# GRU stage: the chunk's last x-addition and state difference move from VectorE to GpSimd

## The chip, the cores and the metric

The kernel runs on one core of one Trainium2 chip. The metric is the time of one execution on the device in microseconds (us), lower is better. The engines of the core are named TensorE (PE in the profile; PEld is its loading of weights), VectorE (DVE), ScalarE (ACT), GpSimd (POOL) and SyncE (SP, which here issues most DMAs).

## What is computed

Two layers are applied to `x` of shape (2, 2048, 512): a mixture of experts with a residual, and then a GRU with a residual. Only the GRU is touched by the change:

```python
def step(h, xs):
    xzt, xrt, xht = xs
    z = sigmoid(xzt + h @ U_z + vz)
    r = sigmoid(xrt + h @ U_r + vr)
    hh = tanh(xht + r * h @ U + vh)
    h_new = (1.0 - z) * h + z * hh
    return (h_new, h_new)
# x1 = x + experts(x);  out = x1 + (all states h of the GRU over x1)
```

The state `h` has 512 numbers for each of two sequences, and there are 2048 time steps. `x @ W` for all steps is known before the recurrence starts; `h @ U` is what makes it serial.

## The kernel before

The experts and the input shares `x @ W` are done in the first 1300 us or so. Then `gru` (L1067) runs the recurrence, not step by step but in chunks of 128 time steps: it starts from a guess of all states of a chunk, and repeats seven "turns" (`TURNS`, k = 0 to 6), each of which computes the gates of all 128 steps from the states of the turn before by matmuls and then puts the states together again by one scan over time. The state of step 127 of a chunk starts the next. There are 16 chunks; each has the two sequences as two streams, b = 0 and b = 1, that run one behind the other, so that one stream's matmuls lie beside the other's work on ScalarE and VectorE. Tiles are 128 partitions by 4x128 elements (512 a partition) for each stream.

Work of one turn and one stream: TensorE seeds a bank of PSUM with the input share (L1188) and adds 16 matmuls a gate (L1163); ScalarE takes sigmoid or tanh of the sums (r L1308, z L1314 or L1316, candidate L1322); VectorE makes r*h (L1420, L1423 or L1426), for TensorE's candidate sum, then 1-z (L1447, the first three turns alone), z*candidate (`gain`, L1451 or L1459) and the scan (L1392). The first three turns (k < `EXACT` = 3) work in float16, the later ones in float32, where TensorE gets only the change of h since the turn before (`steps`, L1470, L1429, L1434). Turns 1 and 6 leave the reset gate as it is. The states of turn 5 and of turn 6 lie in two different buffers (`state(b, k)`, L1111); the first of them is written again by turn 3 of the next chunk and the second by turn 4.

When a chunk's seven turns are done, three things are left, and they are done inside the turns of the next chunk:
- `add_x` (L1401): y = x_add + last states, one VectorE instruction a stream (L1405), in turn 0, after both streams' r*guess. TensorE turns y into rows in turn 1 (`turn_y`, L1168, L1266), ScalarE copies them out of PSUM (`keep_y`, L1284) and SyncE stores them (L1151).
- `changed` (L1394): change = states of turn 6 minus those of turn 5, one VectorE instruction a stream (L1398), in turn 2, after both streams' r*h. ScalarE squares and sums it in turn 5 (`square_change`, L1290).
- two copies of the last column (L1466), which start the next chunk's scans; they come right after the last scan of a stream.

After the last chunk `add_x` and `changed` run once more, at the end (L1477, L1478). A short check (`all_settled`, L1481) follows; the step-by-step version behind it runs only if the check fails, and it doesn't run here.

Each engine runs its instructions in the written order; semaphores alone tie the engines together. The order is written out by hand in `turn`, once for each engine. GpSimd has no instructions in this stage. SyncE loads `x_add` (L1141) after `y_done` of the chunk before, about 16 us into a chunk.

Of the kernel before, what the change touches and what calls it, by code (L numbers as in the profile page):

```python
# [5 lines left out]
ALU = mybir.AluOpType  # L6
# [28 lines left out]
CHUNKS = T // CH  # L35
PER_TILE = TILE // CH
TURNS = 7
EXACT = 3
# [1028 lines left out]
def gru(nc, g, out):  # L1067
# [4 lines left out]
    with ExitStack() as ctx:  # L1072
# [4 lines left out]
        share_in, guess, x_add = sb("share_in", [P, 3, KD, CH]), sb("guess_in", flat, F16), sb("x_add", flat)  # L1077
# [7 lines left out]
        change = ctx.enter_context(nc.sbuf_tensor("change", [P, B, KD, CH], F32))  # L1085
        square = ctx.enter_context(nc.sbuf_tensor("square", [P, CHECKS, B, 2, KD, CH], F16))
        y, y_rows = sb("y", flat), sb("y_rows", [P, D])
# [5 lines left out]
        share_loaded, guess_loaded, x_add_loaded = sem("share_loaded"), sem("guess_loaded"), sem("x_add_loaded")  # L1093
# [4 lines left out]
        keep_done, gain_done, h_done, h_step_done = sem("keep_done"), sem("gain_done"), sem("h_done"), sem("h_step_done")  # L1098
        begun = sem("begun")
        h_fine_done, rh_fine_done = sem("h_fine_done"), sem("rh_fine_done")  # L1100
        change_done = sem("change_done")
        squared, change_squared = [ctx.enter_context(nc.semaphore(n)) for n in ("squared", "change_squared")]
        y_done, y_turn_done, y_kept, y_stored = sem("y_done"), sem("y_turn_done"), sem("y_kept"), sem("y_stored")
# [3 lines left out]
        streams = range(B)  # L1107
        before = lambda t: t[:, :, 0:CH]
        after = lambda t: t[:, :, 1:CH + 1]

        state = lambda b, k: states[(k - EXACT) % 2][b]  # L1111
# [7 lines left out]
        def all_chunks(eng, turn):  # L1119

            for k in range(TURNS):
                turn(0, k, False)
            with eng.Fori(0, CHUNKS - 1) as c:
                for k in range(TURNS):
                    turn(c + 1, k, True)

        with nc.Block() as block:
            @block.sync
            def _(sp):
                for b in streams:  # L1130
                    sp.sem_inc(y_done[b], 1)
                    sp.sem_inc(y_stored[b], 16)
                    sp.dma_start(share_in[b][:], shares[b * CHUNKS]).then_inc(share_loaded[b], 16)
                    sp.dma_start(guess[b][:], guesses[b * CHUNKS]).then_inc(guess_loaded[b], 16)
                with sp.Fori(0, CHUNKS // PER_TILE) as i, sp.Fori(0, PER_TILE) as q:
                    c = i * PER_TILE + q

                    after_c = (c + 1) % CHUNKS
                    for b in streams:
                        sp.wait_ge(y_done[b], c + 1)  # L1140
                        sp.dma_start(x_add[b][:], g.x1_t[b * (TILES // B) + i]  # L1141
                                     [:, :, bass.ds(q * CH, CH)]).then_inc(x_add_loaded[b], 16)
                    for b in streams:
                        sp.wait_ge(h_done[b], TURNS * c + 1)
                        sp.dma_start(guess[b][:], guesses[b * CHUNKS + after_c]).then_inc(guess_loaded[b], 16)
                    for b in streams:
                        sp.wait_ge(seeded[b], 3 * (c + 1))
                        sp.dma_start(share_in[b][:], shares[b * CHUNKS + after_c]).then_inc(share_loaded[b], 16)
                    for b in streams:
                        sp.wait_ge(y_kept[b], c + 2)  # L1150
                        sp.dma_start(out[b, bass.ds(c * CH, CH), :], y_rows[b][:]).then_inc(y_stored[b], 16)  # L1151
                for b in streams:
                    sp.wait_ge(y_stored[b], 16 * (CHUNKS + 1))
                    sp.wait_ge(share_loaded[b], 16 * (CHUNKS + 1))
                    sp.wait_ge(guess_loaded[b], 16 * (CHUNKS + 1))
# [120 lines left out]
            def _(act):  # L1276
# [13 lines left out]
                def square_change(count):  # L1290
                    for b in streams:
                        act.wait_ge(change_done[b], count)
                    nc.scalar.activation(square[:, FINE, :, 0], change[:], ACT.Square,
                                         accum_out=g.left[:, FINE, bass.ds(count - 1, 1)]).then_inc(change_squared, 1)
# [84 lines left out]
                square_steps(CHUNKS - 1, EXACT + 3)  # L1379
                square_change(CHUNKS)  # L1380

            @block.vector
            def _(dve):
                for b in streams:
# [4 lines left out]
                def scan(to, keep, gain):  # L1389

                    flat = lambda t: t[:].rearrange("p k t -> p (k t)")
                    return nc.vector.tensor_tensor_scan(flat(to), flat(keep), flat(gain), 0.0, ALU.mult, ALU.add)  # L1392

                def changed(count):  # L1394

                    for b in streams:
                        dve.wait_ge(change_squared, count)
                        nc.vector.tensor_tensor(change[:, b], after(state(b, TURNS - 1)), after(state(b, TURNS - 2)),  # L1398
                                                ALU.subtract).then_inc(change_done[b], 1)

                def add_x(count):  # L1401
                    for b in streams:
                        dve.wait_ge(x_add_loaded[b], 16 * count)
                        dve.wait_ge(y_turn_done[b], count)
                        nc.vector.tensor_tensor(y[b][:], x_add[b][:], after(state(b, TURNS - 1)), ALU.add  # L1405
                                                ).then_inc(y_done[b], 1)

                def turn(c, k, followed):
                    n = c * TURNS + k
# [6 lines left out]
                    def reset_states(b, k):  # L1416
                        if k in RESETS:
                            dve.wait_ge(r_done[b], resets(c, k))
                        if k == 0:
                            nc.vector.tensor_tensor(rh16[b][:], r16[b][:], guess[b][:], ALU.mult).then_inc(rh_done[b], 1)  # L1420
                        elif k <= EXACT:
                            dve.wait_ge(h_done[b], c * TURNS + k)
                            nc.vector.tensor_tensor(rh16[b][:], r16[b][:], before(h16[b]), ALU.mult  # L1423
                                                    ).then_inc(rh_done[b], 1)
                        elif k in RESETS:
                            nc.vector.tensor_tensor(product(b, k)[:], r[b][:], before(state(b, k - 1)), ALU.mult  # L1426
                                                    ).then_inc(rh_made[b], 1)
                            dve.wait_ge(rh_made[b], c * (FINE - 1) + k - EXACT)
                            nc.vector.tensor_tensor(rh_step(b, k), product(b, k)[:],  # L1429
                                                    rh16[b][:] if k == EXACT + 1 else product(b, k - 1)[:],  # L1430
                                                    ALU.subtract).then_inc(rh_step_done[b], 1)
                        else:
                            dve.wait_ge(h_step_done[b], c * FINE + k - EXACT)
                            nc.vector.tensor_tensor(rh_step(b, k), r[b][:], h_step(b, k), ALU.mult  # L1434
                                                    ).then_inc(rh_step_done[b], 1)

                    if k in RESETS:
                        for b in streams:
                            reset_states(b, k)
                    if k == 0 and followed:  # L1440
                        add_x(c)
                    if k == EXACT - 1 and followed:
                        changed(c)
                    for b in streams:
                        if k < EXACT:
                            dve.wait_ge(z_done[b], n + 1)
# [26 lines left out]
                        if k + 1 < TURNS and k + 1 not in RESETS:  # L1473
                            reset_states(b, k + 1)

                all_chunks(dve, turn)
                add_x(CHUNKS)  # L1477
                changed(CHUNKS)  # L1478


def all_settled(nc, g):  # L1481
# [165 lines left out]
def build(nc, x, cond, router_w, router_t_w, router_bias, sw1, sw3, sw2, rw1, rw2,  # L1647
# [18 lines left out]
    with ExitStack() as ctx:  # L1666
# [37 lines left out]
        with ExitStack() as weights:  # L1704
            g.w_hi, g.w_lo = [sb(f"w_{s}", [P, 3, KD, D], F32R, weights) for s in ("hi", "lo")]
            input_shares(nc, g, w_first, w_first_loaded, (w_r, w_z, w_c), (u_r, u_z, u_c))
        gru(nc, g, out)
        all_settled(nc, g)
        step_by_step(nc, g, (u_r, u_z, u_c), out)
# [28 lines left out]
```

## Time and profile before

| | |
|---|---|
| median of 3 runs | 2155.56 us (2154.53 to 2160.21) |
| the profiled execution, its own time | 2156.12 us |
| its span in the trace | 2154.4 us |
| mean granted TensorE clock | 0.97 of full speed |
| GRU stage in the trace | about 1309 to 2151 us, 16 chunks, some 52.3 us each |

The profile is one execution. Busy shares of the whole span mix the stages; the GRU stage is read from windows of single chunks and from the instructions in order of time. In such rows the first number is the start in us from the span's start, the second the duration; "idle before" is time in which the engine had nothing to do, with what ended it.

### The profile page before, as it was taken

How to read it: one execution, taken by the hardware profiler on the slowest of the kernel's cores; microseconds unless marked ns; L12 is line 12 of the kernel's file. 1: busy time of each engine (PE TensorE's matmuls, PEld its weight loads, DVE VectorE, ACT ScalarE, POOL GpSimd, SP SyncE). 2: the span in 40 equal slices, each digit the busy share in tenths (PEclk: the TensorE clock that was granted, in tenths of full speed). 3: DMA queues.
4: the chain of work that ended last, by engine and by line, in shares of the span. 5: the costliest groups of instructions: out<-in, count | busy, mean ns of one | idle time of the engine just before them, and what ended most of it. 6: DMA issues, size and time to landing. Idle time of an engine off the chain costs nothing. (4 is left out here: it accounts for less than half of the span.)

```text
span 2154.4 us, 43149 instructions
## 1 busy us (share of the span) xinstructions
PE 1932.6 (90%) x17191; PEld 1631.1 (76%) x17191; DVE 1226.8 (57%) x2046; ACT 954.3 (44%) x1644; POOL 192.7 (9%) x246
## 2 busy tenths in 40 slices
PE   7689999999997999956998987888888899899897
PEld 3377888888886888845886866888888888888886
DVE  2632222323225555534556535888888888888887
ACT  1211110111104555531334244777777777777777
POOL 0004720000000111122222100000000000000000
PEclk9899999999998999987999998999999999999999
DMA  8778731111015444445665632111111111111111
GB/s 307 240 328 335 262 128 58 58 58 58 2 56 155 149 151 153 154 160 182 238 212 198 205 127 89 56 54 54 54 54 54 54 54 54 54 54 54 54 54 63
DMA packets 126730, 262.84 MB, mean 122 GB/s; under 512 B 26421, under 2 KB 59445, under 8 KB 118090
## 3 DMA queue, kind: packets, MB, share of 16 engines
q1 hardware_dynamic: 108106, 201.14, 27.0%
q0 software_dynamic: 18560, 60.83, 7.9%
q8 instruction: 42, 0.69, 0.1%
q14 instruction: 22, 0.18, 0.0%
HBM read 144.49 MB, written 117.44 MB: 122 GB/s over the span
## 5 line engine op out<-in xcount | busy, mean ns | idle before, releaser
L1163 PE MATMUL gate_b<-steps,u_hi 128*128 128x128 f16 x4096 | 255.0, 219 | 63.5 <-DVE steps L1470 59.3
L1163 PEld LDWEIGHTS gate_b<-steps,u_hi 128*128 128x128 f16 x4096 | 229.8, 98 | 87.8 <-DVE steps L1470 74.6
L1392 DVE TENSOR_TENSOR_SCAN h_b<-keep_b,gain_b 128x520 f32<-128x520 f32 (+1 forms) x224 | 278.2, 1242 | 15.4 <-DVE gain_b L1451 2.9
L601 DVE TENSOR_TENSOR plain<-plain,factor_s 128x512 f32<-128x512 f32 x64 | 44.0, 688 | 376.3 <-PE factor_s L528 345.0
L565 ACT ACTIVATE plain<-up_s 128x512 f32<-128x512 f32 x64 | 38.3, 598 | 454.4 <-PE up_s L528 454.4
L1163 PE MATMUL gate_b<-h_b,u_hi 128*128 128x128 f16 x2560 | 164.0, 219 | 21.8 <-DVE h_b L1392 20.0
L1163 PEld LDWEIGHTS gate_b<-h_b,u_hi 128*128 128x128 f16 x2560 | 148.5, 97 | 36.0 <-DVE h_b L1392 31.0
L1322 ACT ACTIVATE cand_b<-gate_b 128x512 f32<-128x512 f32 (+1 forms) x224 | 133.8, 598 | 81.5 <-PE gate_b L1163 79.6
L909 PE MATMUL in_bank<-in_x_hi,w_hi 128*128 128x512 f32 x384 | 156.2, 407 | 3.2 <-DVE in_x_lo L1009 3.2
L910 PE MATMUL in_bank<-in_x_lo,w_hi 128*128 128x512 f32 x384 | 153.5, 400 | 0.0
L911 PE MATMUL in_bank<-in_x_hi,w_lo 128*128 128x512 f32 x384 | 152.9, 398 | 0.0
L1163 PE MATMUL gate_b<-rh_b,u_hi 128*128 128x128 f16 x2048 | 135.9, 219 | 0.7
L1163 PEld LDWEIGHTS gate_b<-rh_b,u_hi 128*128 128x128 f16 x2048 | 116.6, 98 | 15.3 <-issue 7.0
L1188 PE MATMUL gate_b<-share_in_b,ident_r 128*128 128x512 f32 x261 | 109.6, 462 | 20.1 <-DMA share_in_b<-input_shares 20.1
L1308 ACT ACTIVATE r_b<-gate_b 128x512 f16<-128x512 f32 (+1 forms) x160 | 95.6, 597 | 58.7 <-PE gate_b L1163 58.7
L947 ACT ACTIVATE in_shares<-in_bank,gate_bias 128x512 f32<-128x512 f32 x48 | 32.8, 686 | 191.4 <-PE in_bank L911 177.5
L526 PE MATMUL up_s<-x_hi_s,shared_hi 128*128 128x512 f32 x256 | 102.8, 402 | 10.4 <-PEq L410 5.6
L768 DVE TENSOR_TENSOR rt_x_lo<-rt_x_turn,rt_x_hi 128x512 fp32r<-128x512 f32 x72 | 49.8, 692 | 106.9 <-ACT rt_x_hi L733 106.9
L1316 ACT ACTIVATE z_b<-gate_b 128x512 f32<-128x512 f32 x128 | 76.5, 598 | 73.2 <-PE gate_b L1163 73.2
L1049 DVE TENSOR_SCALAR in_shares<-in_bank,gate_bias 128x512 f32<-128x512 f32 x48 | 35.8, 746 | 126.4 <-PE in_bank L911 126.4
L1459 DVE TENSOR_TENSOR gain_b<-z_b,cand_b 128x512 f32<-128x512 f32 x128 | 88.0, 688 | 31.2 <-ACT cand_b L1322 29.5
L528 PE MATMUL up_s<-x_hi_s,shared_lo 128*128 128x512 f32 x256 | 101.7, 397 | 0.0
(225 smaller groups left out, 4256.1 us busy)
## 6 DMA issues: line engine op xcount, KB each, us to landing
share_in_b<-input_shares SPq DMA_DIRECT2D x34, 768.0 KB, 5.2
input_shares<-in_shares SPq DMA_DIRECT2D x24, 1024.0 KB, 4.0
x_sorted<-nothing_s SPq DMA_DIRECT2D x1, 18432.0 KB, 48.1
rt_x_in<-x_sorted SPq DMA_DIRECT2D x72, 256.0 KB, 2.7
routed_rows<-rt_rows POOLq DMA_DIRECT2D x72, 256.0 KB, 2.5
plain<-x_t SPq DMA_DIRECT2D x17, 1024.0 KB, 6.7
x_rows<-in_x_dram SPq DMA_DIRECT2D x10, 1024.0 KB, 8.5
x_t<-x_cols SPq DMA_DIRECT2D x8, 1024.0 KB, 10.7
```

What stands on the lines that cost most here:

```text
L526: nc.tensor.matmul(to, a_hi, b_hi, start=first and k == 0, stop=False)
L528: ins = nc.tensor.matmul(to, a_lo, b_hi, start=False, stop=last and k == len(slots) - 1)
L909: nc.tensor.matmul(to, g.w_hi[:, c, k, cut], x_hi[q][:, k, :], start=k == 0, stop=False)
L910: nc.tensor.matmul(to, g.w_hi[:, c, k, cut], x_lo[q][:, k, :], start=False, stop=False)
L911: last = nc.tensor.matmul(to, g.w_lo[:, c, k, cut], x_hi[q][:, k, :], start=False, stop=k == KD - 1)
L1163: ins = nc.tensor.matmul(to[:, m, :], weights[:, k, m * P:(m + 1) * P], columns[:, k, :], start=False, stop=m == KD - 1 and k == KD - 1, s ...
L1188: nc.tensor.matmul(bank[b][gate][:].rearrange("p k t -> p (k t)"), ident_r[:], share_in[b][:, gate].rearrange("p k t -> p (k t)").bitcast( ...
L1308: nc.scalar.activation((r16 if k <= EXACT else r)[b][:], bank[b][R][:], ACT.Sigmoid).then_inc(r_done[b], 1)
L1316: nc.scalar.activation(z[b][:], bank[b][Z][:], ACT.Sigmoid)
L1322: nc.scalar.activation((cand16 if coarse else cand)[b][:], bank[b][C][:], ACT.Tanh).then_inc(cand_done[b], 1)
L1392: return nc.vector.tensor_tensor_scan(flat(to), flat(keep), flat(gain), 0.0, ALU.mult, ALU.add)
L1459: nc.vector.tensor_tensor(after(gain[b]), z[b][:], cand[b][:], ALU.mult).then_inc(gain_done[b], 1)
```

## The change

GpSimd gets a block of its own in the stage. After the last scan of a chunk it makes both streams' y, and then both streams' `change`; VectorE loses these four instructions a chunk. VectorE waits in turn 3 until GpSimd has read the states that turns 3 and 4 write again. The other engines' programs are as before.

```diff
+            @block.gpsimd
+            def _(pool):
+                def finish(count):
+                    for b in streams:
+                        pool.wait_ge(h_done[b], TURNS * count)
+                        pool.wait_ge(x_add_loaded[b], 16 * count)
+                        pool.wait_ge(y_turn_done[b], count)
+                        nc.gpsimd.tensor_tensor(y[b][:], x_add[b][:], after(state(b, TURNS - 1)), ALU.add
+                                                ).then_inc(y_done[b], 1)
+                    for b in streams:
+                        pool.wait_ge(change_squared, count)
+                        nc.gpsimd.tensor_tensor(change[:, b], after(state(b, TURNS - 1)), after(state(b, TURNS - 2)),
+                                                ALU.subtract).then_inc(change_done[b], 1)
+                with pool.Fori(0, CHUNKS) as c:
+                    finish(c + 1)
...
-                def changed(count):
-                    for b in streams:
-                        dve.wait_ge(change_squared, count)
-                        nc.vector.tensor_tensor(change[:, b], ...
-                def add_x(count):
-                    for b in streams:
-                        dve.wait_ge(x_add_loaded[b], 16 * count)
-                        dve.wait_ge(y_turn_done[b], count)
-                        nc.vector.tensor_tensor(y[b][:], ...
...
-                    if k == 0 and followed:
-                        add_x(c)
-                    if k == EXACT - 1 and followed:
-                        changed(c)
+                    if k == EXACT and followed:
+                        for b in streams:
+                            dve.wait_ge(y_done[b], c + 1)
+                            dve.wait_ge(change_done[b], c)
...
                 all_chunks(dve, turn)
-                add_x(CHUNKS)
-                changed(CHUNKS)
```

## Rows read from the trace of the kernel before

**Rows 1.** The page: the span, and each engine's busy time, share, instructions.
```profile
span 2154.4 us, 43149 instructions
PE 1932.6 (90%) x17191; PEld 1631.1 (76%) x17191; DVE 1226.8 (57%) x2046; ACT 954.3 (44%) x1644; POOL 192.7 (9%) x246
```

**Rows 2.** Busy time in the stretch of one chunk: engines, granted clock, DMA share, GB/s.
```profile
1520.50:1572.77 52.27, 46.85 (x732) 42.93 (x730) 43.02 (x67) 38.19 (x67) 0.00 (x0) 1.00 0.16 55
```

**Rows 3.** VectorE in order of time, end of a chunk and turn 0.
```profile
1515.87 0.18 DVE L1466 CAST gain_b<-h_b 128x4 f16<-128x4 f32 x1
...
1516.22 0.69 DVE L1459 TENSOR_TENSOR gain_b<-z_b,cand_b 128x512 f32<-128x512 f32 x1
...
1518.72 0.43 DVE L1420 TENSOR_TENSOR rh_b<-r_b,guess_in_b 128x512 f16<-128x512 f16 x1 [0.25 <-ACT r_b L1308]
1519.57 0.43 DVE L1420 TENSOR_TENSOR rh_b<-r_b,guess_in_b 128x512 f16<-128x512 f16 x1 [0.43 <-ACT r_b L1308]
1519.92 1.29 DVE L1405 TENSOR_TENSOR y_b<-x_add_b,h_b 128x512 f32<-128x512 f32 x2
...
1521.32 0.42 DVE L1451 TENSOR_TENSOR gain_b<-z_b,cand_b 128x512 f16<-128x512 f16 x1
1521.94 1.24 DVE L1392 TENSOR_TENSOR_SCAN h_b<-keep_b,gain_b 128x520 f16<-128x520 f16 x1 [0.19 <-DVE gain_b L1451]
```

**Rows 4.** ScalarE and TensorE in order of time, turns 0 and 1.
```profile
1519.20 1.07 PE L1163 MATMUL gate_b<-rh_b,u_hi 128*128 128x128 f16 x16
...
1520.31 0.60 ACT L1322 ACTIVATE cand_b<-gate_b 128x512 f16<-128x512 f32 x1 [0.77 <-PE gate_b L1163]
...
1522.17 0.94 PE L1188 MATMUL gate_b<-share_in_b,ident_r 128*128 128x512 f32 x3
...
1523.24 1.09 PE L1163 MATMUL gate_b<-h_b,u_hi 128*128 128x128 f16 x16
```

**Rows 5.** All three engines in order of time, turns 2 and 3.
```profile
1533.08 1.29 DVE L1398 TENSOR_TENSOR change<-h_b 128x512 f32<-128x512 f32 x2
1533.64 0.59 ACT L1322 ACTIVATE cand_b<-gate_b 128x512 f16<-128x512 f32 x1
1534.48 0.42 DVE L1451 TENSOR_TENSOR gain_b<-z_b,cand_b 128x512 f16<-128x512 f16 x1
1536.31 3.03 PE L1163 MATMUL gate_b<-h_b,u_hi 128*128 128x128 f16 x48 [1.24 <-DVE h_b L1392]
1541.01 0.69 DVE L1459 TENSOR_TENSOR gain_b<-z_b,cand_b 128x512 f32<-128x512 f32 x1 [0.58 <-ACT cand_b L1322]
```

**Rows 6.** VectorE, turn 2 of the first chunk, which has no difference to make.
```profile
1325.73 0.43 DVE L1451 TENSOR_TENSOR gain_b<-z_b,cand_b 128x512 f16<-128x512 f16 x1 [0.89 <-ACT cand_b L1322]
```

**Rows 7.** GpSimd's groups by shape, whole execution.
```profile
L572 POOL MEMSET nothing_s<- 128x2048 f32 x1 | 1.8, 1806 | 114.0 <-POOLq L410 114.0
L79 POOL MEMSET carry<- 128x256 f32 x1 | 0.3, 307 | 0.0
L86 POOL TENSOR_SCALAR_AFFINE_SELECT ident<-ident 128x128 f32<-128x128 f32 x1 | 0.3, 294 | 0.2 <-POOL numbers L82 0.2
```

**Rows 8.** VectorE and GpSimd in order of time, in the shared expert's stage.
```profile
212.43 0.98 POOL L584 DMA_INDIRECT x_sorted<-x_moved_s,place  x1 [0.30 <-issue]
213.00 0.64 DVE L604 CAST hid_hi_s<-plain 128x512 fp32r<-128x512 f32 x1
213.67 0.69 DVE L606 TENSOR_TENSOR hid_lo_s<-plain,hid_hi_s 128x512 fp32r<-128x512 f32 x1
213.72 1.48 POOL L584 DMA_INDIRECT x_sorted<-x_moved_s,place  x1 [0.30 <-issue]
...
246.12 0.43 DVE L604 CAST hid_hi_s<-plain 128x512 fp32r<-128x512 f32 x1
```

**Rows 9.** VectorE and ScalarE at the end of the last chunk.
```profile
2145.53 1.29 DVE L1405 TENSOR_TENSOR y_b<-x_add_b,h_b 128x512 f32<-128x512 f32 x2
...
2150.15 1.04 ACT L1293 ACTIVATE square<-change 128x1024 f16<-128x1024 f32 x1
```

More of the change, by code:

```diff
@@ L1392, in scan @@
                     return nc.vector.tensor_tensor_scan(flat(to), flat(keep), flat(gain), 0.0, ALU.mult, ALU.add)
-                def changed(count):
-                    for b in streams:
-                        dve.wait_ge(change_squared, count)
-                        nc.vector.tensor_tensor(change[:, b], after(state(b, TURNS - 1)), after(state(b, TURNS - 2)),
-                                                ALU.subtract).then_inc(change_done[b], 1)
-                def add_x(count):
-                    for b in streams:
-                        dve.wait_ge(x_add_loaded[b], 16 * count)
-                        dve.wait_ge(y_turn_done[b], count)
-                        nc.vector.tensor_tensor(y[b][:], x_add[b][:], after(state(b, TURNS - 1)), ALU.add
-                                                ).then_inc(y_done[b], 1)
                 def turn(c, k, followed):
```

## The prediction

> **What bounds the kernel now.** I read the page first: TensorE is busy for 90% of the span of 2154.4 us, VectorE for 57%, GpSimd for 9% [rows 1]. These shares mix stages, so the busy time by stretches came next, over one chunk of the GRU stage. A chunk takes 52.27 us, with TensorE busy for 46.85, VectorE for 43.02, ScalarE for 38.19 and GpSimd for nothing, the TensorE clock granted in full [rows 2]. No engine is full; TensorE's missing 5.4 us are gaps in which it waits for VectorE. Then the instructions in order of time, to see what stands in the chain around the four instructions that move.
>
> Turn 0: r*guess of stream 0 starts at 1518.72 on VectorE, after 0.25 us of waiting for ScalarE [rows 3]; TensorE's matmuls on it start at 1519.20, at its end [rows 4]. So that instruction has nothing to spare. The two x-additions run from 1519.92 for 1.29 us, and z*candidate starts behind them at 1521.32, the scan at 1521.94 [rows 3]. ScalarE had the candidate ready at 1520.31 + 0.60 = 1520.91 [rows 4]. The scan ends at 1523.18, and TensorE's first matmul of turn 1 starts at 1523.24 [rows 4]. From there TensorE's gaps are closed until turn 2.
>
> Turn 2: the two differences run from 1533.08 for 1.29 us, z*candidate starts at 1534.48, and TensorE then has a gap of 1.24 us up to 1536.31, in which it waits for the scan [rows 5]. But the candidate was ready only at 1533.64 + 0.59 = 1534.23 [rows 5]. The first chunk has no difference to make, and there the same instruction stood 0.89 us idle for that candidate [rows 6].
>
> **What the removal gives.** VectorE loses 4 instructions a chunk, two pairs of 1.29 us, 2.58 in all. Most of that lay beside the wait for ScalarE.
> - Turn 0: z*candidate could start at about 1520.95 and not 1521.32: 0.37 us. What is late next is TensorE: three seeds start at 1522.17, about 0.23 each, so they are done near 1522.87, and the matmuls of 1523.24 can come 0.37 earlier at most. Both limits say 0.37.
> - Turn 2: z*candidate could start at about 1534.27 and not 1534.48: 0.21 us, and TensorE's gap shrinks by as much.
> Together 0.58 us a chunk, in the 15 chunks that follow another: 8.7 us. Six semaphore waits go, and four come in turn 3; there VectorE is idle for 0.58 us before z*candidate at 1541.01 [rows 5], which hides them. What GpSimd has to be ready with by then was due some 20 us earlier, so VectorE does not stand in these waits. If that cover were gone, everything behind them on VectorE's queue, both streams' turn 3, would stand with them.
>
> **What the addition costs.** GpSimd has no two-input elementwise row in this trace. Its memset of 2048 elements a partition takes 1806 ns and that of 256 takes 307 [rows 7], so 0.84 ns an element; for 512 elements one pass is 0.43 us. A select over 128 elements, which reads and writes, takes 294 [rows 7], that is 0.19 beyond its pass. Lower end: one pass and 0.09, 0.52 us. Upper end: three passes (two reads, one write) and 0.1, about 1.4 us. I take two reads one behind the other, 2 x 0.43 + 0.19 = 1.05 us, since both inputs must come in. Beside nothing else, four of them are 4.2 us in a chunk of 52: GpSimd never becomes the bound, and y is there long before TensorE turns it, five or more us later.
>
> The price is what it does to VectorE. In the expert stage a GpSimd indirect DMA takes 0.98 us, and one beside a two-input VectorE instruction takes 1.48; a VectorE cast beside one takes 0.64 where 0.43 is usual; the two-input one kept its 0.69 [rows 8]. So the two engines do hold each other up over SBUF, by 0.2 to 0.5 us here. These GpSimd instructions hardly read SBUF; the new ones read 1024 elements a partition. The bounds of what one costs VectorE are 0 (all of the delay falls on GpSimd) and its whole length, plus what the delay makes longer. I take its whole length for one that starts first, because the cast shows that VectorE can be the one that waits.
>
> The Trainium skill speaks against this change (SBUF — State Buffer, section on who interferes with whom): a VectorE instruction with two SBUF inputs and a GpSimd instruction that reads SBUF share one read port, and the one that issues second is blocked until the first is done. The lengthened rows fit it in kind; no row here has the pair that it names. Nearly every VectorE instruction of this stage has two SBUF inputs.
>
> Worked through a chunk's end, with 1.05 us each:
> - y of stream 0: GpSimd starts when the scan of stream 0 is done, about 1515.9, and holds to 1516.95. z*candidate of stream 1, due at 1516.22 [rows 3], starts at 1516.97: 0.75 late. The scan of stream 1 too.
> - y of stream 1: starts at about 1519.0, at that scan's end, and holds to 1520.05. r*guess of stream 0, due at 1518.72, starts at 1520.07: 1.35 late, with TensorE's matmuls on it, the candidate, and the scan, less what the removal gives. 1.35 - 0.58 = +0.77 us a chunk.
> - Two differences: between r*guess and the late candidate VectorE idles, as it did for 0.43 us before 1519.57 and as the x-additions now leave free, about 1.2 us in all after r*guess of stream 1 and 1-z; one difference fits in. The other either falls into the dense rows before the scan, 1.05 more (+1.82 a chunk), or slips to turns with idle time (+0.77). I take the middle, +1.3: 15 x 1.3 = 19.5 us.
> - The end: the last chunk's z*candidate is 0.75 late; against it, y of stream 1 is done 1.05 us after the last scan, and not at 2145.53 + 1.29 = 2146.82, about 0.5 earlier; the differences stay ahead of the square at 2150.15 [rows 9]. +0.3.
> TensorE's run from turn 0 to turn 2 is closed, so a late start is not caught up there; the gaps later are waits in the same chain and move along.
>
> By its own time of 2156.12 the sum is 2156.12 + 19.5 + 0.3 = 2175.9; the median of the runs is 0.56 lower than that execution, so 2175.
>
> The Trainium skill's figure for GpSimd's two-input addition (GPSIMD Engine Reference, section on elementwise work) is about 2.6 cycles an element, which I estimate at 1.17 us for 512. By it each op is 0.12 longer and the sum some 5 us higher, near 2180.
>
> **Rivals.**
> - *No contention that VectorE feels.* GpSimd's reads lie beside VectorE's, or GpSimd alone waits. For it: the two-input VectorE instruction that kept its 0.69 while GpSimd took 1.48 [rows 8]. Against: the cast of 0.64 in the same rows. Then the 8.7 us come, and 0.5 at the end: 2156.1 - 9.2 = 2147, against the median 2146. It decides at r*guess of stream 0: up to a delay of 0.58 us there the change is no loss.
> - *Short holds.* The instruction takes 0.52 us, or the port is shared in turns. With 0.52: z*candidate of stream 1 0.2 late, r*guess 0.2 to 0.3 late, net -0.35 a chunk, 2151; with half the hold of my forecast (r*guess 0.7 late, one difference half in the way) +0.4, 2162. Middle 2156: no change.
> - *Long holds in the dense place.* 1.4 us each: r*guess about 2.05 late, and one difference in the way: 2.05 - 0.58 + 1.4 = 2.9 a chunk, 43 us, 2199. Against it: three passes need a write that can't overlap the reads.
> - That the change doesn't do what it says I leave out: the four instructions go to another engine by name.
>
> **How the numbers follow.** What this kernel's runs can tell from no change is about 0.3%, 6.5 us: 2149 to 2162. Forecast, held for the whole instruction (2162 to 2195, likeliest 2175): 0.56. No contention (2146): 0.28. Short holds: 0.12, of which 0.02 above the bound, 0.01 below it and 0.09 within. Long holds: 0.04. Faster 0.29, same 0.09, slower 0.62. Range 2145 to 2195: it takes in the rival on the other side, and leaves out the long holds.
>
> **What would show it.** Right: in turn 0 TensorE has a new gap of more than 1 us before its r*guess matmuls; z*candidate of stream 1 in turn 6 starts 0.7 us or so later behind the scan of stream 0; VectorE's two-input rows lengthened or late beside GpSimd's; a chunk of 53.5 us. Wrong: VectorE's rows unchanged in length and spacing there, a chunk of 51.7 us, TensorE's gap in turn 2 down to about 1.0. If GpSimd's rows are far from 1.05 us, the size is off and not the direction.

## The result, and the profile after

The changed kernel takes 2183.23 us (median of 4 runs, 2182.32 to 2186.23) against 2157.89 for the kernel before in the runs beside it (4 runs): a ratio of 1.0119, 95% interval 1.0101 to 1.0137. It is slower by 25 us. The profiled execution took 2182.32 us with a span of 2180.5, 26.1 more than before.

The busy time of one chunk, from one r*guess of stream 0 to the next (stretch, its length, then the engines' busy time in the order TensorE, weight loads, VectorE, ScalarE, GpSimd; granted clock, DMA share, GB/s):

```profile
1416.43:1470.45 54.02, 46.82 (x728) 42.91 (x728) 44.57 (x64) 38.18 (x66) 5.28 (x5) 1.00 0.16 53
```

The same stretch of the kernel before:

```profile
1466.48:1518.72 52.24, 46.82 (x732) 42.92 (x729) 43.01 (x67) 38.18 (x67) 0.00 (x0) 1.00 0.17 55
```

A chunk is 1.78 us longer, and that is nearly the whole loss: from the first chunk's r*guess to the last chunk's, 15 chunks on, the two traces take 810.6 and 784.5 us, a difference of 26.1 (15 x 1.78 would be 26.7; the first chunks of a run differ a little from the later ones). What follows the last r*guess of stream 0 is another 0.9 us longer (61.8 against 60.9), and in this execution the stage happened to start 0.9 us earlier. TensorE's and ScalarE's work is the same, so the 1.78 us are gaps. VectorE has fewer instructions (64 against 67 here; four less over a whole chunk and one more at the stretch's edge) and is busy for 1.56 us longer: four instructions of 0.69 us are gone, and yet its busy time rose. GpSimd's two new groups, whole execution (lines of the changed kernel; its L1410 is the scan and L1424 the r*guess that were L1392 and L1420):

```profile
L1394 POOL TENSOR_TENSOR change<-h_b 128x512 f32<-128x512 f32 x32 | 46.7, 1476 | 0.0
L1390 POOL TENSOR_TENSOR y_b<-x_add_b,h_b 128x512 f32<-128x512 f32 x32 | 37.9, 1184 | 878.9 <-DVE h_b L1410 878.9
```

Where VectorE's time went is seen at the chunk's end. VectorE, TensorE and GpSimd in order of time, to be laid beside [rows 3] and [rows 4]:

```profile
1412.03 0.18 DVE L1471 CAST gain_b<-h_b 128x4 f16<-128x4 f32 x1
1412.11 0.17 DVE L1471 COPY gain_b<-h_b 128x4 f32<-128x4 f32 x1
1412.21 1.19 POOL L1390 TENSOR_TENSOR y_b<-x_add_b,h_b 128x512 f32<-128x512 f32 x1 [46.85 <-DVE h_b L1410]
1412.38 1.58 DVE L1464 TENSOR_TENSOR gain_b<-z_b,cand_b 128x512 f32<-128x512 f32 x1
1413.99 1.24 DVE L1410 TENSOR_TENSOR_SCAN h_b<-keep_b,gain_b 128x520 f32<-128x520 f32 x1
...
1415.31 1.18 POOL L1390 TENSOR_TENSOR y_b<-x_add_b,h_b 128x512 f32<-128x512 f32 x1 [1.91 <-DVE h_b L1410]
1415.35 1.18 DVE L1471 COPY gain_b<-h_b 128x4 f32<-128x4 f32 x1
1416.43 1.83 DVE L1424 TENSOR_TENSOR rh_b<-r_b,guess_in_b 128x512 f16<-128x512 f16 x2
1416.45 2.95 POOL L1394 TENSOR_TENSOR change<-h_b 128x512 f32<-128x512 f32 x2
1416.90 1.07 PE L1163 MATMUL gate_b<-rh_b,u_hi 128*128 128x128 f16 x16 [1.58 <-DVE rh_b L1424]
...
1418.18 1.37 DVE L1452 TENSOR_SCALAR keep_b<-z_b 128x512 f16<-128x512 f16 x1
1419.47 0.42 DVE L1456 TENSOR_TENSOR gain_b<-z_b,cand_b 128x512 f16<-128x512 f16 x1
1420.09 1.24 DVE L1410 TENSOR_TENSOR_SCAN h_b<-keep_b,gain_b 128x520 f16<-128x520 f16 x1 [0.20 <-DVE gain_b L1456]
...
1421.39 1.08 PE L1163 MATMUL gate_b<-h_b,u_hi 128*128 128x128 f16 x16 [0.58 <-DVE h_b L1410]
```

Read it by the ends. GpSimd's first addition ends at 1413.40, and z*candidate, which was issued at 1412.38 and takes 0.69 us alone, ends at 1413.96: it ran behind the addition. The second addition ends at 1416.49, and a copy of four elements a partition, 0.17 us alone, ends at 1416.53. The pair of r*guess takes 1.83 us; the longest single one is 1.49 against 0.43. 1-z takes 1.37 instead of 0.29 and ends at 1419.55, when the differences are done (1419.40). Each of GpSimd's four instructions holds up exactly one VectorE instruction. Twice a VectorE instruction was first and GpSimd waited: the differences average 1.48 us here, against 1.27 where nothing is beside them.

TensorE has a new gap of 1.58 us ahead of its matmuls on r*guess, and one of 0.58 ahead of turn 1. In turn 2 its gap went from 1.24 us [rows 5] to 1.02:

```profile
1434.23 3.03 PE L1163 MATMUL gate_b<-h_b,u_hi 128*128 128x128 f16 x48 [1.02 <-DVE h_b L1410]
```

1.58 + 0.58 - 0.22 = 1.94, less the 0.08 and 0.13 us that TensorE waited in the first two places before: 1.73 of the 1.78.

### The profile page after: what moved, and what is told of

It is laid out like the page before. It is cut to its first block and busy times, and to the rows that moved or that the text cites. A ratio compares the mean times of both kernels' runs of the same rounds, so it can differ in the third digit from the quotient of the medians.

```text
span 2180.5 us, 43244 instructions
## 1 busy us (share of the span) xinstructions
PE 1928.3 (88%) x17191; PEld 1629.0 (75%) x17191; DVE 1249.2 (57%) x1982; ACT 953.5 (44%) x1644; POOL 274.7 (13%) x310
## 5 line engine op out<-in xcount | busy, mean ns | idle before, releaser
L1410 DVE TENSOR_TENSOR_SCAN h_b<-keep_b,gain_b 128x520 f32<-128x520 f32 (+1 forms) x224 | 278.2, 1242 | 15.5 <-DVE gain_b L1456 2.9
L1390 POOL TENSOR_TENSOR y_b<-x_add_b,h_b 128x512 f32<-128x512 f32 x32 | 37.9, 1184 | 878.9 <-DVE h_b L1410 878.9
L1464 DVE TENSOR_TENSOR gain_b<-z_b,cand_b 128x512 f32<-128x512 f32 x128 | 102.2, 798 | 31.1 <-ACT cand_b L1322 29.5
L662 POOL DMA_DIRECT2D routed_rows<-rt_rows x72 | 38.9, 541 | 616.7 <-ACT rt_rows L751 616.7
```

The source lines that it names most:

```text
L1464: nc.vector.tensor_tensor(after(gain[b]), z[b][:], cand[b][:], ALU.mult).then_inc(gain_done[b], 1)
```

## Experiments

The theory H: while a GpSimd instruction that reads SBUF runs, the VectorE instruction behind it waits until it is done, and the loss is what VectorE had to do in that time. The rivals: the new waits and signals cost the time (W); GpSimd's mere presence or any access costs it; the loss goes with GpSimd's busy time and not with its place. All chunk lengths below are from one r*guess of stream 0 to the next in the trace; within a run they repeat to 0.03 us from the fourth chunk on, while the time of a whole run moves by several us from one run to the next. In the traces the stage starts anywhere between 1307.2 and 1312.1 us, which alone is 5 us.

**Signals without the work.** GpSimd waits and signals as in the changed kernel; y and the difference's buffer are set to zero once, so neither the x-addition nor the difference is computed:

```diff
-                        nc.gpsimd.tensor_tensor(y[b][:], x_add[b][:], after(state(b, TURNS - 1)), ALU.add
-                                                ).then_inc(y_done[b], 1)
+                        pool.sem_inc(y_done[b], 1)
...
+                        pool.sem_inc(change_done[b], 1)
```

> GpSimd waits and signals as in the changed kernel but makes neither y nor the difference (both are zero, so the output lacks the GRU's part and x). Theory H (GpSimd's instructions hold up VectorE): all of the loss is in the instructions' data, so what is left is the pure gain of the removal, 0.58 us in each of 15 chunks: a chunk of about 51.7 us against 52.27 before, some 8 to 9 us faster than before. Rival W (the new waits of VectorE in turn 3, or GpSimd's signalling, cost the time): still slower than before, a chunk near 54.0 us.

2146.73 us against 2156.93, ratio 0.9957 (0.9943 to 0.9971), a chunk of 51.76 us:

```profile
1468.01:1519.77 51.76, 46.71 (x732) 42.93 (x729) 40.79 (x62) 38.04 (x67) 0.00 (x0) 1.00 0.17 56
```

So rival W falls: the waits cost nothing, the removal alone gives 52.24 - 51.76 = 0.48 us a chunk, and the four instructions' own work costs 54.02 - 51.76 = 2.26. Of the 0.48, turn 2 gives 0.22 (TensorE's gap is 1.02 us here too) and turn 0 the other 0.26. The rows of turn 0 show why it isn't more:

```profile
1522.61 1.24 DVE L1414 TENSOR_TENSOR_SCAN h_b<-keep_b,gain_b 128x520 f16<-128x520 f16 x1 [0.20 <-DVE gain_b L1460]
...
1523.22 0.94 PE L1189 MATMUL gate_b<-share_in_b,ident_r 128*128 128x512 f32 x3
...
1524.00 1.09 PE L1164 MATMUL gate_b<-h_b,u_hi 128*128 128x128 f16 x16
```

The scan ends at 1523.85, which is 4.08 us after r*guess of stream 0 began at 1519.77; before, it was 1523.18 - 1518.72 = 4.46 [rows 3]. VectorE is 0.38 us earlier, but TensorE's matmuls are only 0.29 earlier (4.23 against 4.52): they start 0.15 us behind the scan's end where it was 0.06 before, and 0.78 us behind the start of their three seeds. The seeds are what is late next.

**Writes only.** GpSimd fills the two buffers with zeros and reads nothing, so again neither result is made:

```diff
-                        nc.gpsimd.tensor_tensor(y[b][:], x_add[b][:], ...
+                        nc.gpsimd.memset(y[b][:], 0.0).then_inc(y_done[b], 1)
...
+                        nc.gpsimd.memset(change[:, b], 0.0).then_inc(change_done[b], 1)
```

> GpSimd fills y and the difference with zeros (same bytes written, nothing read; the output lacks x and the GRU's part). If what blocks VectorE's two-input instructions is GpSimd's reading: z*candidate of turn 6 back at 0.69 us and r*guess at 0.43, a chunk of 51.7 to 52.0 us; only the copy and the 1-z of one input may still be lengthened, by a fill's 0.5 us or so. Rival (any access of GpSimd blocks every VectorE instruction over SBUF): each of the four costs about its own 0.5 us, z*candidate near 0.9 us, a chunk of about 52.3 us.

2148.76 us, ratio 0.9965 (0.9954 to 0.9975), a chunk of 51.77 us. VectorE and GpSimd in order of time, at the same place:

```profile
1516.38 0.52 POOL L1392 MEMSET y_b<- 128x512 f32 x1 [48.01 <-DVE h_b L1411]
1516.50 0.69 DVE L1465 TENSOR_TENSOR gain_b<-z_b,cand_b 128x512 f32<-128x512 f32 x1
```

The fill lies across the start of z*candidate, which keeps its 0.69 us. Writing alone did not hold a two-input VectorE instruction. Whether it would hold one of one input this run can't tell: the fills were over before 1-z came.

**One input.** GpSimd copies the states into y, without adding x, and the difference's buffer (zeros) onto itself:

```diff
-                        nc.gpsimd.tensor_tensor(y[b][:], x_add[b][:], ...
+                        nc.gpsimd.tensor_copy(y[b][:], after(state(b, TURNS - 1))).then_inc(y_done[b], 1)
...
+                        nc.gpsimd.tensor_copy(change[:, b], change[:, b]).then_inc(change_done[b], 1)
```

> GpSimd copies the last states into y, and the difference's buffer (zeros) onto itself: one input each, so half the reading of the changed kernel; x isn't added and the difference isn't made. If reading is what holds VectorE: z*candidate of turn 6 and the small copy are lengthened, but by what a copy lasts (0.5 to 0.7 us) less the 0.2 that it starts earlier, so about 0.3 to 0.5; a chunk of 51.8 to 52.6 us, between the fills (51.77) and the change (54.02). If one-input instructions of GpSimd don't hold VectorE: 51.8 with nothing lengthened.

2154.92 us against 2155.87, ratio 0.9995 (0.9984 to 1.0005), a chunk of 52.23 us:

```profile
1516.29 0.61 POOL L1397 COPY y_b<-h_b 128x512 f32<-128x512 f32 x1 [47.50 <-DVE h_b L1416]
1516.41 1.04 DVE L1470 TENSOR_TENSOR gain_b<-z_b,cand_b 128x512 f32<-128x512 f32 x1
```

A copy of 0.61 us holds z*candidate too, by 0.35 us where the addition of 1.18 held it by 0.89. The hold follows the reading instruction's length; holds of half the length just eat up the gain of the removal. Nor do the two engines have to read the same tile: z*candidate reads z and the candidate, GpSimd reads the states.

**Each half alone.** First the x-additions on GpSimd and the differences on VectorE in turn 2, as before; then the other way round (the differences are let go by the last scans, the x-additions are in turn 0):

```diff
-                    for b in streams:
-                        pool.wait_ge(change_squared, count)
-                        nc.gpsimd.tensor_tensor(change[:, b], ...
...
+                    if k == EXACT - 1 and followed:
+                        changed(c)
```

> Only the x-additions are on GpSimd; the differences are on VectorE in turn 2 as before. Theory H: z*candidate of stream 1 in turn 6 about 1.57 us and the copy 1.18 as in the changed kernel, TensorE's gap ahead of r*guess about 1.58; the matmuls of turn 1 without a wait of their own beyond that; no 0.22 won in turn 2. Net +1.58 - 0.37 = +1.2 us a chunk, a chunk of about 53.4, some +17 us. Rival (each half carries half of the +1.75): +0.9 a chunk, +13 us.

2174.80 us, ratio 1.0090 (1.0073 to 1.0107), a chunk of 53.52 us, +1.28. TensorE's gap ahead of r*guess is 1.61 us, z*candidate takes 1.58, the copy 1.17.

```diff
-                        nc.gpsimd.tensor_tensor(y[b][:], x_add[b][:], ...
...
+                    if k == 0 and followed:
+                        add_x(c)
```

> Only the differences are on GpSimd, at once after the last scan of stream 1; the x-additions are on VectorE in turn 0 as before. Theory H: the first difference starts behind the last scan of stream 1 and blocks the small copy for about 1.18 us and r*guess of stream 0 with it (some 1.0 us late after 0.25 of idle time), the second blocks one more instruction; against 0.22 won in turn 2: +1.0 to +1.5 a chunk, 53.3 to 53.8, some +15 to +22 us. The two halves alone then lose more together than the change does, since each meets the same dense place. Rival (loss proportional to GpSimd's busy time): 2.95 of 5.3 us, +1.0 a chunk.

2173.19 us, ratio 1.0080 (1.0063 to 1.0096), a chunk of 53.34 us, +1.10:

```profile
1519.68 0.17 DVE L1474 COPY gain_b<-h_b 128x4 f32<-128x4 f32 x1
1519.70 2.69 POOL L1390 TENSOR_TENSOR change<-h_b 128x512 f32<-128x512 f32 x2 [50.65 <-DVE h_b L1406]
1520.09 2.58 DVE L1427 TENSOR_TENSOR rh_b<-r_b,guess_in_b 128x512 f16<-128x512 f16 x2 [0.25 <-ACT r_b L1308]
```

Which VectorE instruction is held hangs on hundredths of a microsecond: here the small copy slipped past, where the theory had expected it to be held, and both r*guess paid, 2.58 us for the pair. The halves lose 1.28 + 1.10 = 2.38 us together, more than the change's 1.78, as expected. A loss in proportion to GpSimd's busy time fits the second half alone (+1.0 was its number there), but not the first (half of the loss would be +0.9, and +1.28 came) and not the sum; the next run excludes it outright.

**The same differences where VectorE is idle.** Each is let go by stream 0's r*h of turn 2 and of turn 3:

```diff
+                with pool.Fori(0, CHUNKS - 1) as c:
+                    for b in streams:
+                        pool.wait_ge(rh_done[0], (c + 1) * (EXACT + 1) + EXACT + b)
+                        change_of(b, c + 1)
+                for b in streams:
+                    change_of(b, CHUNKS)
```

> The same two differences on GpSimd as in the run with the differences alone, but each is let go by stream 0's r*h of turn 2 and of turn 3, behind which VectorE idles 1.40 and 1.51 us for ScalarE; the x-additions stay on VectorE in turn 0. Theory H (a hold that costs only what VectorE would have done meanwhile): 1.18 us fits into both idle times, so nothing is lost and the 0.2 us of turn 2 are won: a chunk near 52.05 us, 3 us faster than before, no VectorE instruction lengthened. Rival (GpSimd's arithmetic beside VectorE costs by itself, wherever it lies): about the +1.05 of the run with the differences at the chunk's end, 53.3.

2156.01 us against 2155.87, ratio 0.9998 (0.9987 to 1.0008), a chunk of 52.04 us:

```profile
1531.49 0.43 DVE L1431 TENSOR_TENSOR rh_b<-r_b,h_b 128x512 f16<-128x512 f16 x1 [0.54 <-ACT r_b L1308]
...
1532.14 1.27 POOL L1387 TENSOR_TENSOR change<-h_b 128x512 f32<-128x512 f32 x1 [43.97 <-DVE rh_b L1431]
...
1533.31 0.42 DVE L1431 TENSOR_TENSOR rh_b<-r_b,h_b 128x512 f16<-128x512 f16 x1 [1.40 <-ACT r_b L1308]
1533.65 0.29 DVE L1456 TENSOR_SCALAR keep_b<-z_b 128x512 f16<-128x512 f16 x1
```

The same work costs +1.10 us a chunk at one place and -0.20 at another: the place decides. The 3 us that follow from 15 x 0.20 do not show in the medians (by the interval it is at most 2.8 us faster, and at most 1.7 slower); the gain is read from the chunk's length alone. A part is lost at the end of the kernel: the last chunk's differences follow its last scans at once, a small copy takes 1.26 us there beside each, and the stretch behind the last r*guess of stream 0 is 63.1 us against 60.9. GpSimd's row starts 0.22 us after stream 0's r*h has ended and ends at 1533.41, 0.1 after the start of stream 1's r*h, which kept its 0.42 us; the place is just wide enough.

**No GpSimd: VectorE's own order.** The gain of the removal needs only that the four instructions lie where VectorE idles. VectorE makes the x-additions between the two r*h of turn 2, the differences between those of turn 3. TensorE's transposes must then go behind turn 2, and ScalarE's copies of them into turn 4:

```diff
                     if k in RESETS:
                         for b in streams:
                             reset_states(b, k)
+                            if k == EXACT - 1 and followed and b == 0:
+                                add_x(c)
+                            if k == EXACT and followed and b == 0:
+                                changed(c)
-                    if k == 0 and followed:
-                        add_x(c)
-                    if k == EXACT - 1 and followed:
-                        changed(c)
...
-                    if k == 1 and followed:
+                    if k == EXACT - 1 and followed:
                         turn_y(c)
```

> GpSimd does nothing. VectorE makes both x-additions between the two r*h of turn 2 (idle 1.40 us there, work 1.29) and both differences between the two r*h of turn 3 (idle 1.51, work 1.29); TensorE turns y behind turn 2, where it had a gap of 1.24 us, and ScalarE copies it out in turn 4. Expected: the 0.58 us of the removal, and 0.65 to 0.9 more because TensorE's eight transposes leave the closed run of turn 1: 1.2 to 1.45 a chunk, a chunk of 50.8 to 51.1 us, 18 to 22 us faster than before. Rival (the transposes only move along the chain, since TensorE's gap of turn 2 is gone once the scan comes earlier): 0.3 to 0.6 a chunk, 5 to 9 us faster.

2140.13 us against 2155.87, ratio 0.9922 (0.9907 to 0.9938). This version computes the whole result and is faster than both kernels: by 16 us than the kernel before, and by some 42 than the changed one (0.9922 against 1.0119 of the same kernel before). A chunk is 51.21 us, 1.03 less than before; I had expected 1.2 to 1.45 and 18 to 22 us, so this missed and lies between that and its rival (0.3 to 0.6). The next run shows which part fell short.

```profile
1464.55:1515.76 51.21, 46.93 (x732) 42.75 (x729) 43.10 (x67) 37.96 (x67) 0.00 (x0) 1.00 0.16 56
```

> The kernel before with TensorE's transposes behind turn 2 and ScalarE's copies in turn 4, VectorE's order as before. Expected: 0.65 to 0.9 us a chunk less, a chunk of 51.4 to 51.6 us, 10 to 13 us faster than before. Rival as in the run beside it: 52.2, no difference.

With the transposes and ScalarE's copies moved and VectorE's order as before: 2147.97 us, ratio 0.9957 (0.9940 to 0.9974), a chunk of 51.70. So the transposes' place gives 52.24 - 51.70 = 0.54 us and VectorE's order another 0.49, which is the 0.48 of the first run again. I had expected 0.65 to 0.9 from the transposes. The rows of this run show what is late next:

```profile
1526.20 0.71 PE L1188 MATMUL gate_b<-share_in_b,ident_r 128*128 128x512 f32 x2
1526.75 3.22 PE L1163 MATMUL gate_b<-h_b,u_hi 128*128 128x128 f16 x48
...
1532.81 1.04 PE L1173 MATMUL y_turned_b<-ident,y_b 128*128 128x128 f32 x8
1534.21 3.03 PE L1163 MATMUL gate_b<-h_b,u_hi 128*128 128x128 f16 x48 [0.36 <-DVE h_b L1392]
```

In the trace of the kernel before, the same place in turns 1 and 2 read:

```profile
1528.30 1.04 PE L1173 MATMUL y_turned_b<-ident,y_b 128*128 128x128 f32 x8
1529.17 2.90 PE L1163 MATMUL gate_b<-h_b,u_hi 128*128 128x128 f16 x48
```

The transposes took 1529.17 - 1528.30 = 0.87 us of TensorE's closed run, in which it has no gaps. The 48 matmuls of turn 2 now take 3.22 us where they took 2.90 with the transposes ahead of them: they came early enough to wait for stream 1's scan of turn 1 inside the group. 0.87 us of transposes less 0.32 of that wait is 0.55. In the place behind turn 2 the transposes cost nothing; TensorE still waits 0.36 us behind them.

## Why the prediction was right in direction, and where its sizes were off

- What bounds the stage (a chain through ScalarE, VectorE and TensorE, no full engine): shown. With TensorE's busy time unchanged (46.7 to 46.9 us), the chunk went to 54.02 and 51.76 us by what stands in VectorE's way, and to 51.21 by the order on VectorE and TensorE alone.
- The gain of the removal, 0.58 a chunk: measured 0.48 with the work taken out. That kernel's total, 2146.7 us, fell on the 2146 of the rival without contention, partly by luck: its chunks give 15 x 0.48 = 7.2 us and its end 0.9, while the medians differ by 10.2. The part in turn 2 was right (gap 1.24 to 1.02, 0.22). The part in turn 0 was 0.37 and came as 0.26: VectorE was earlier by as much as forecast (0.38), but the step "both limits say 0.37" let TensorE's matmuls start 0.70 us behind the start of their three seeds, and in this run they started 0.78 behind.
- The new waits hidden: shown by the same run.
- GpSimd's instruction at 1.05 us: it missed. The x-addition takes 1.18, the difference 1.27 where nothing is beside it. The Trainium skill's rate for it (GPSIMD Engine Reference, section on elementwise work), by which I had estimated 1.17, agrees with the trace's 1.18 for the addition and was the better number; the difference is 0.1 above it. Two x-additions stand one behind the other ahead of r*guess of stream 0, so 2 x 0.13 = 0.26 us a chunk.
- The holds: z*candidate was to come 0.75 us late; it was issued on time, took 0.89 longer and so ended 0.89 late. r*guess of stream 0 was to start 1.35 late; from the chunk's last scan of stream 0 it is 1416.43 - 1412.03 = 4.40 us, before 1518.72 - 1515.87 = 2.85 [rows 3], so 1.55 late, and with the 0.26 of the op's length taken off, 1.29. The step was right in mechanism. That a VectorE instruction with two SBUF inputs waits to the end of the reading GpSimd instruction ahead of it is what the Trainium skill's rule says (SBUF — State Buffer, section on who interferes with whom), and the runs bear it out: reads hold (two inputs 1.18 us, one input 0.61), a fill beside a two-input instruction doesn't.
- The differences: this step failed in its mechanism and not only in size. "One difference fits in" was wrong, and the 0.53 put down for both was the middle between two ends (0 and 1.05 us) with no row behind it, so that 0.72 came, and not a number further off, is partly luck. Neither fitted in fully: one held r*guess of stream 1 and the other 1-z, which ended 1.37 us after its start, and z*candidate of turn 0 began at 1419.47, though the candidate was there at 1418.61. Both together cost 54.02 - 53.52 = 0.50 us beside the x-additions, plus the 0.22 of turn 2 that they gave back: 0.72 against the 0.53 of the sum.
- The sum: +1.3 a chunk forecast, +1.78 measured. The missing 0.48 is 0.20 from r*guess (0.26 for the instruction's length, less 0.06), 0.10 from the removal and 0.19 from the differences. Over 15 chunks that is 7 us: +19.8 was forecast, +26 is what the two spans show. The end was put at +0.3 and came as +0.9.

What stays open: why the difference takes 1.27 us and the x-addition 1.18, with the same shapes. Their inputs lie differently (both inputs of the difference have rows of 130 elements, one of the x-addition's has 128); no run separated this. Nor did a run put GpSimd beside one of VectorE's scans, so whether a scan is held isn't shown.

## What to carry to other kernels

Moving elementwise work from VectorE to GpSimd did not free VectorE here, where both read SBUF: each GpSimd instruction cost VectorE up to its own whole length, 1.18 us for work that took VectorE 0.65, and nothing only where VectorE stood idle for all of it. Before moving work off an engine that is idle a part of the time, look for the wait in which it can lie on that same engine: here the order of VectorE's own instructions gave 0.49 us a chunk, all that taking the work away gives (0.48). The price of a place is not the length of what is put there but the part of it that outlasts the slack of the next instruction in the chain. And look at what the work's consumer displaces: 0.54 us a chunk lay in eight transposes that stood in TensorE's closed run, one turn ahead of a gap where they cost nothing.

## What the runs showed of the hardware that I had not expected

- A copy of four elements a partition (0.17 us) was held for 1.18 us, and the 1-z of one input (0.29 us) took 1.37: VectorE instructions with a single SBUF input are held as well. The small cast beside it, from float32 to float16, kept its 0.18 us in the same place; it had started 0.04 us before GpSimd.
- The two engines took turns one instruction at a time: in the changed kernel the second r*guess ends at 1418.26, the second difference at 1419.40 and 1-z at 1419.55, each behind the one ahead of it.
